# Another order of elements in the buffer between two VectorE transposes

## The diff under test

The buffer `pool_b` keeps its size and its place. Before, an element of it lay at (n, d, w), w innermost, where n is the group, d the block of 32 features and w the expert within its quarter; w is made up of g, q, o and x. After, it lies at (w, d, n), n innermost. The instructions, their number and their order stay.

```diff
-    blocks = pool_b[:].rearrange("p (n d w) -> p n d w", n=NG, d=DB)
+    blocks = pool_b[:].rearrange("p (w d n) -> p n d w", d=DB, n=NG)
```

## The program it belongs to

```python
x = x + 0.5 * ffn(layernorm(x))
x = x + attn(layernorm(x))          # 4 dilated branches, 16 heads of 16, softmax over 128 tokens
x = x + 0.5 * ffn(layernorm(x))

def ffn(x):                          # per group of 32 tokens; E = 128 experts (32 x 4 sets)
    logits = einsum('ntd,de->nte', grouped, Wc) + bc + tie
    perm = (logits == max over the tokens t of the group)   # each expert takes one token
    permuted = einsum('ntd,nte->ned', grouped, perm)
    inner = relu(einsum('ned,edf->nef', permuted, W1) + b1) # f = 32
    rows = einsum('nef,edf->ned', inner, W2) + b2           # d = 256
    return einsum('ned,nte->ntd', rows, perm)
```

## Where the time went without the edit

| what | value |
|---|---|
| time, median of 2 runs | 145.21 us (145.17 to 145.24) |
| time of the profiled execution | 144.35 us |
| span of its slowest core (core 0) | 142.6 us; others 137.7 to 142.3 |
| mean granted TensorE clock, core 0 | 0.926 |
| busy PE / DVE / ACT / POOL | 114.4 / 82.2 / 42.2 / 9.6 us |
| line 395, 16 transposes PSUM to `pool_b`, 128x512 | 15.6 us busy |
| line 400, 8 transposes `pool_b` to `back`, 128x1024 | 9.3 us busy |
| chain that ended last: PE / DVE / ACT / issue | 53 / 21 / 11 / 9% of the span |

### One profiled run, no edit

One profiled execution on the slowest core, in us unless ns is written; L12 is line 12 of the kernel. 1 busy time (PEld: TensorE's weight loads), 2 busy tenths in 40 slices (PEclk: granted clock), 3 DMA queues, 4 the chain that ended last, 5 costly groups with the idle time before them and its releaser, 6 DMA issues.

```text
span 142.6 us, 3527 instructions; the slowest of 8 cores (137.7 to 142.6 us)
## 1 busy us (share of the span) xinstructions
PE 114.4 (80%) x1567; PEld 78.5 (55%) x1571; DVE 82.2 (58%) x156; ACT 42.2 (30%) x84; POOL 9.6 (7%) x21
## 2 busy tenths in 40 slices
PE   6749897049289956999997999799778997998951
PEld 2236476036135613699895888597553654855610
DVE  0183894005055798169676828212578679369992
ACT  3034483001011023511032612756702469112010
POOL 5065100000000000000000000000000520000000
PEclk9977999965955999999999879999999999999999
DMA  3679999999999600000000000000000000000013
GB/s 98 151 178 297 306 326 333 333 324 361 277 333 350 279 2 0 0 0 5 0 0 5 0 5 0 2 5 0 0 0 0 5 0 0 5 5 5 0 37 110
DMA packets 3438, 14.74 MB, mean 103 GB/s; under 512 B 352, under 2 KB 1632, under 8 KB 2272
## 3 DMA queue, kind: packets, MB, share of 16 engines
q1 hardware_dynamic: 2864, 13.89, 30.0%
q10 hardware_dynamic: 560, 0.63, 1.8%
HBM read 14.00 MB, written 0.52 MB: 102 GB/s over the span
## 4 chain that ended last, share of the span: by engine, by line
PE 53%; DVE 21%; ACT 11%; issue 9%; DMA 4%; DVEq 0%; ACTq 0%
PE PS L595 8%; PE PS L574 7%; DVE back L400 7%; ACT pool_a L252 5%; PE PS L687 4%; PE PS L663 4%; DMA x<-in_x 4%; PE PS L639 4%; PE PS L702 4%; PE PS L513 3%; DVE pool_b L395 3%; DVE mw L441 3%; PE PS L584 3%; PE PS L522 3%; DVE st L341 2%
## 5 line engine op out<-in xcount | busy, mean ns | idle before, releaser
L513 PE MATMUL PS<-idle 128*128 128x512 bf16 x63 | 18.3, 419 | 1.6 <-POOL idle L180 1.3
L395 DVE STREAM_TRANSPOSE pool_b<-PS 128x512 f32<-128x512 f32 x16 | 15.6, 1051 | 6.9 <-PE PS L595 6.9
L574 PE MATMUL PS<-w,pool_a 128*32 128x64 f32 x512 | 10.2, 237 | 9.4 <-issue 7.8
L574 PEld LDWEIGHTS PS<-w,pool_a 128*32 128x32 f32 x512 | 8.8, 121 | 11.5 <-issue 9.1
L287 ACT ACTIVATE pool_a<-PS 128x512 f32<-128x512 f32 x16 | 8.4, 601 | 14.9 <-PE PS L687 14.9
L441 DVE TENSOR_REDUCE mw<-PS 128x4 f32<-128x512 f32 x16 | 9.9, 685 | 4.9 <-PE PS L663 4.9
L595 PE MATMUL PS<-w,hT 64*32 64x256 f32 x256 | 11.5, 466 | 1.0 <-issue 0.5
L388 DVE TENSOR_TENSOR back<-PS,b 128x256 f32<-128x256 f32 x8 | 3.4, 424 | 14.7 <-PE PS L574 14.7
L203 POOL TENSOR_TENSOR pool_r<-xn,pool_r 128x512 fp32r<-128x512 f32 x4 | 5.2, 1317 | 99.4 <-ACT pool_r L243 99.4
L257 ACT ACTIVATE hT<-PS 128x256 f32<-128x256 f32 x8 | 3.1, 383 | 28.9 <-PE PS L584 28.9
L513 PEld LDWEIGHTS PS<-idle 128*128 128x128 bf16 x67 | 6.8, 106 | 8.7 <-issue 3.7
(11 more groups left out here) (75 smaller groups left out, 163.9 us busy)
## 6 DMA issues: line engine op xcount, KB each, us to landing
w<-in_w SPq DMA_DIRECT2D x8, 1024.0 KB, 18.3
wqkv<-in_wqkv SPq DMA_DIRECT2D x4, 768.0 KB, 31.8
wo<-in_wo SPq DMA_DIRECT2D x1, 1024.0 KB, 31.7
b<-in_b SPq DMA_DIRECT2D x1, 512.0 KB, 8.1
out<-x SPq DMA_DIRECT2D x4, 128.0 KB, 1.8
x<-in_x SPq DMA_DIRECT2D x1, 256.0 KB, 5.9
x<-in_x ACTq DMA_DIRECT2D x1, 256.0 KB, 6.1
first<-in_first ACTq DMA_DIRECT2D x1, 210.5 KB, 5.4
```

The lines of the kernel that those rows point to most:

```text
L395: dve.transpose(by_octet[:, g, o], PS[:, 2 * (g % 2) + o].rearrange("p (q d s) -> p q d s", q=QD, d=DB)).then_inc(s_blocks, 1)
L513: pe.matmul(PS[:, bank], idle[:, 0:P], idle[:], start=True, stop=True)
L574: op = pe.matmul(PS[k * 32:(k + 1) * 32, HID[g % 2], at:at + XF], PT[:, c, xs:xs + X2].rearrange("p x n -> p (x n)"), w1[:, g * OQ + m, c, ...
```

## Timing with the edit

Run time went up by 3.7%.

| what | before | after |
|---|---|---|
| time, median | 145.21 us (10 runs, 142.99 to 147.3) | 150.22 us (11 runs, 148.34 to 153.04) |
| ratio of the times | | 1.0366, 95% interval 1.027 to 1.0463 |
| profiled execution: its time, its span | 144.35, 142.6 us | 148.71, 146.9 us |
| median over the cores of the mean granted clock (die 0, die 1) | 0.935, 0.922 | 0.904, 0.894 |

The kernel became slower: the two sets of times do not overlap. The ratio compares fast runs alone, those in which neither die (cores 0 to 3, cores 4 to 7) fell behind the other at a lower clock.

The account below looks back on a forecast made before the run. VectorE alone was taken to bound the end of both expert layers. Four cheaper line 395 transposes in the chain save 1.4 us, line 400's strided reads add nothing: 145.2 - 1.4 = 143.8 us, range 143.2 to 150.0 us.

Parts of the forecast that it names:

- VectorE's transposes set the end of both expert layers, and TensorE follows: Ends of both expert layers: VectorE alone holds the chain, through lines 395 and 400; TensorE only follows, tile by tile.
- the new store saves 0.36 us for each transpose of the first kind, 1.4 us in the chain: Line 395: from 1,051 to about 690 ns each; only the last two per layer lie in the chain, 4 x 0.36.
- a read with a step of 512 bytes is free for VectorE: Line 400, about 1.16 us each, all eight in the chain: taken as free, though no row showed such a read.
- the dearer case: Line 400: scattered reads cost what scattered stores do, 6.1 us more, about 149.9 us; slower by over 2% had 0.38.
- 0.57 for no change: Whole kernel: the chance given to a time within 2% of the 145.2 us before.
- the unshown assumption: Line 400: the 512-byte read costs nothing extra, since VectorE takes about one nanosecond an element even in order.
- The price of the scattered store: From a copy storing at 64 bytes against a contiguous addition: (1,070 - 692) / 512 = 0.74 ns an element.

## Looking back

### Why the prediction was wrong

The main cause of the slowdown is the read of the second kind of transpose (line 400, `pool_b` to `back`). With a step of 512 bytes it takes about 1.90 us instead of 1.21; all eight lie in the chain of waits, which makes 5.5 us there. With the strided read put in alone, and the store left as it was, the second transposes took 1,892 ns each; with the new store alone, 1,214 ns. Against it stand 1.3 us that the new store of the first kind (line 395) saves in the chain, and on top come about 2 us of lower TensorE clock behind the longer transposes.

- **That VectorE's transposes set the end of both expert layers, and TensorE follows: right about VectorE.** The last pair of the first kind and all four of the second kind stand in the chain in both layers, before and after. That TensorE "only follows" left out that it also loses speed while it waits; see the last point but one.
- **That the new store saves 0.36 us for each transpose of the first kind, 1.4 us in the chain: right in mechanism, slightly too large.** They fell from 1,051 to 696 ns, and the two pairs in the chain from 1.95 to 1.32 us each, 1.26 us together. With the new store alone the second layer's end fell by the same 0.63 us.
- **That a read with a step of 512 bytes is free for VectorE, as it needs about a nanosecond for an element anyway: wrong, and this is the step that failed.** The step costs about (1,901 - 1,214) / 1,024 = 0.67 ns an element. With eight different steps in one kernel, 4 and 8 bytes took 1,245 ns for 1,024 elements, and 16, 32, 64, 128, 256 and 512 bytes took 1,859 to 1,993 ns. At 16 bytes nothing is left to save, so the cost is no matter of great distance; nor is it a conflict of a power of two, since 528 bytes took 1,992 ns. The Trainium skill, page "Advanced Engine Details and Errata", section "SBUF Cachelines", states lines of 16 bytes, of which at least two accesses in a row should fall into the same one. The traces agree: at 8 bytes two neighbours share 16 bytes and the read is at full speed, at 16 bytes none do and it is not. No row of the profile before showed such a read, but rows showed the scattered store, and the price read from them, 0.74 ns an element, was near the 0.67 measured.
- **That the dearer case would end at about 149.9 us, if a read cost what a store does: near the 150.22 us measured, but with terms off in both directions, so that part of the nearness is luck.** It had 6.1 us for the reads (5.5 measured) and nothing for TensorE's clock. While TensorE waited for the longer transposes it was busy for 2.05 of 4.88 us, and its granted clock fell from 1.00 to 0.57 in that stretch, mostly the lower level. The last eight sums then took 1.08 instead of 0.64 us, and eight idle products ahead of the attention 3.53 us; at the upper level such eight took 1.83 us. With idle products put between the sums the clock held 1.00, and the stretch from the last pair of transposes to the attention fell from 16.38 to 14.80 us (medians of the cores), the second layer's end from 10.36 to 9.97. The Trainium skill, page "TensorE: Matmul & The Clock Gate", section "Loop structure matters more than you think", shows a loop in which each product waits long for a DMA and so runs cold. The windows agree in direction, but here TensorE waited for VectorE, and only 0.66 to 1.56 us at a time before the sums of each tile (the slowest core).
- **The range, 143.2 to 150.0 us, and 0.57 for no change: both leaned on the unshown assumption.** The price of the scattered store was the only evidence on scattered access, and it spoke for a cost. The case that followed them should have had the larger chance, and the range a margin over its 149.9 us.

VectorE's 4.2 us and the clock's 2.1 us, as medians over the cores, sum to more than the 5.0 us by which the times differ. In the two profiled executions the means over the eight cores nearly close the gap: of 6.34 us at the two layers' ends, 0.52 us come off as the last transposes of the first kind start earlier in the first layer, and 0.67 us as the attention is shorter, which leaves 5.15 us. Not settled is what makes the attention shorter. On the three cores that lost most at the first layer's end it ran at a granted clock of 1.00 and took 71.3 to 71.7 us, on the other five at 0.98 and 73.0 to 73.2 us; but with the idle products put in, five cores that lost nothing there had the short attention too.

### What to carry to other kernels

A change that moves a stride from a store to a read moves the cost, it does not remove it: price both sides at the rate of the nearest scattered access in the trace, and weight them by where they lie. Here 16 cheaper stores had 4 in the chain and 8 dearer reads had all 8 there, while VectorE's total busy time was almost the same (82.2 and 82.7 us). Where a VectorE transpose stands in the chain, keep the innermost step of its float32 read from SBUF at 8 bytes or below (other VectorE instructions and types were not tried), and when a wait of TensorE grows, look at its granted clock behind that wait.

### What was not expected of the hardware

- The read's cost is a step, not a slope: 1,245 ns at 8 bytes, 1,977 at 16, 1,859 at 64, 1,904 at 512 (128x1024 float32, VectorE transpose from SBUF to SBUF). 12 bytes was not tried.
- The clock can fall in this stage without a longer wait: with the new store alone, which lengthens no wait for the second transposes, five of eight cores still ended the first layer's sums at the lower level (the last eight at 1.08 us, or partly so at 0.82), where all eight cores of the kernel before took 0.64. On those cores the 0.63 us saved was lost again (13.3 to 13.6 us against 12.62). That the shorter store is the cause is not shown: one core of the kernel before lost clock just behind these sums as well (14.30 us), and each kernel was traced in one execution only. What tipped it was not separated.
